# One attention stage: PE's work in a third reordered, and the causal mask of the diagonal maxima added by DVE instead of PE

## The diff under test

The mask matmul of the diagonal maxima pieces (L909) goes; DVE adds a mask, now 512 columns wide in fp32, in the instruction that takes the maximum. Before each such instruction DVE waits for its own last maxima instruction and increments a semaphore. In a third, PE now makes the maxima piece first, then the scores with their mask, then the values; the transposition of the maxima comes first in its third. In each value pair the matmul of the small parts (130 columns) comes ahead of that of the large parts (195 columns). DVE's sums of the outputs move later by a third or two.

```diff
-        mask_q = c.sb("at_mask_q", [P, P], BF16)
+        mask_q = c.sb("at_mask_q", [P, BANK])
+        masked = c.sb("at_masked", [P, 2, BANK], BF16)
+        gate = c.sem("at_gate")
...
-                    out, at = ps_m[(u * M_SLOTS + slot) % 2], i * P - first
-                    diagonal = 0 <= at < last - first
+                    out = ps_m[(u * M_SLOTS + slot) % 2]
                     mm = pe.matmul(out[:, 0:last - first], q_split[:, a, i * P:(i + 1) * P],
-                                   k_twice[:, a, first:last], start=True, stop=not diagonal)
-                    if diagonal:
-                        mm = pe.matmul(out[:, at:at + P], ident16[:, :], mask_q[:, :], start=False, stop=True)
+                                   k_twice[:, a, first:last], start=True, stop=True)
                     mm.then_inc(m_ready, 1)
...
                     mm = pe.matmul(out, k_rest[:, u, keys], q_shift[:, u, first:last], start=False, stop=part > 0)
+                    if part > 0:
+                        mm.then_inc(s_ready, 1)
+
+                def mask_scores(h, p, x):
+                    j, part, first, last, _ = s_pieces[p][x]
                     if part == 0:
-                        mm = pe.matmul(ps_s[slot % 2][:, j * P - first:(j + 1) * P - first], ident16[:, :],
-                                       mask_k[:, :], start=False, stop=True)
-                    mm.then_inc(s_ready, 1)
+                        pe.matmul(ps_s[(p * EACH + x) % 2][:, j * P - first:(j + 1) * P - first], ident16[:, :],
+                                  mask_k[:, :], start=False, stop=True).then_inc(s_ready, 1)
...
-                        pe.matmul(o_tile(i, VCOLS), w_hi[:, p, at:at + P], v_parts[:, u, j, :],
+                        pe.matmul(o_tile(i, VLESS), w_lo[:, p, at:at + P], v_parts[:, u, j, 0:VLESS],
                                   start=opens, stop=False, skip_group_check=True)
-                        mm = pe.matmul(o_tile(i, VLESS), w_lo[:, p, at:at + P], v_parts[:, u, j, 0:VLESS],
+                        mm = pe.matmul(o_tile(i, VCOLS), w_hi[:, p, at:at + P], v_parts[:, u, j, :],
                                        start=False, stop=j == min(i, TPB // 2), skip_group_check=True)
...
                         for x in range(EACH):
-                            scores(h, p, x)
-                            if p == 2 and x == 0:
-                                if late:
-                                    values(*late, x)
-                                if after:
-                                    transposed_maxima(after)
+                            if p == 2 and x == 0 and after:
+                                transposed_maxima(after)
                             if soon:
                                 maxima(soon, (p + 2) % STEPS * EACH + x)
-                            if late and not (p == 2 and x == 0):
+                            scores(h, p, x)
+                            mask_scores(h, p, x)
+                            if late:
                                 values(*late, x)
...
-                    dve.tensor_reduce(mx2[:, u, i, x:x + 1],
-                                      ps_m[(u * M_SLOTS + slot) % 2][:, 0:min(last, (i + 1) * P) - first],
-                                      AX_X, ALU.max).then_inc(m_read, 1)
+                    width = min(last, (i + 1) * P) - first
+                    found = ps_m[(u * M_SLOTS + slot) % 2][:, 0:width]
+                    if last > i * P:
+                        dve.wait_ge(m_read, n * M_SLOTS + slot + 1)
+                        dve.sem_inc(gate, 1)
+                        dve.tensor_tensor_reduce(masked[:, (u * M_SLOTS + slot) % 2, 0:width], found, mask_q[:, BANK - width:BANK], 1.0, -3.0e38,
+                                                 ALU.add, ALU.max, mx2[:, u, i, x:x + 1]).then_inc(m_read, 1)
+                    else:
+                        dve.tensor_reduce(mx2[:, u, i, x:x + 1], found, AX_X, ALU.max).then_inc(m_read, 1)
...
                         join_maxima(after)
-                    if before:
-                        sum_parts(before, 1)
-                    if after:
                         shift_row(after)
                     for x in range(EACH):
                         if after2:
                             maxima(after2, x)
-                        if x < 2 and before:
-                            sum_parts(before, 2 + x)
+                        if x > 0 and before:
+                            sum_parts(before, x)
+                    if before:
+                        sum_parts(before, 3)
```

More of the change, by code:

```diff
@@ L885, in _ @@
                 pool.wait_ge(cleared, 2)
-                pool.affine_select(out=mask_q[:, :], in_=mask_q[:, :], pattern=[[-1, P]], compare_op=ALU.is_ge,
-                                   fill=MASKED, base=0, channel_multiplier=1).then_inc(consts, 1)
+                pool.affine_select(out=mask_q[:, :], in_=mask_q[:, :], pattern=[[-1, BANK]], compare_op=ALU.is_ge,
+                                   fill=MASKED, base=BANK - P, channel_multiplier=1).then_inc(consts, 1)
                 pool.affine_select(out=mask_k[:, :], in_=mask_k[:, :], pattern=[[1, P]], compare_op=ALU.is_ge,
```

## The computation

```python
scores = jnp.einsum('bhqd,bhkd->bhqk', q, kj) * SCALE
causal = j0 + k_off > q_idx
scores = jnp.where(causal[None, None], -jnp.inf, scores)
chunk_max = scores.max(axis=-1, keepdims=True)
new_m = jnp.maximum(m, chunk_max)
...
exp_c = jnp.exp(scores - new_m)
new_s = s * exp_old + exp_c.sum(axis=-1, keepdims=True)
out = out * (s / new_s) * exp_old + jnp.einsum('bhqk,bhkd->bhqd', exp_c / new_s, vj)
```

## Baseline

| what | value |
|---|---|
| time, median of 3 runs | 3385.69 us (3381.33 to 3390.5) |
| profiled execution: time, span | 3390.42 us, 3388.7 us |
| PE, share of the span | 94% |
| DVE, ACT, POOL | 58%, 33%, 40% |
| L875, count | 256 (4 for each of 64 heads) |
| granted PE clock, mean | 0.971 |

### Profiler output for the unedited kernel

One profiled execution on the slowest core, in us unless ns is written; L12 is line 12 of the kernel. 1 busy time (PEld: TensorE's weight loads), 2 busy tenths in 40 slices (PEclk: granted clock), 3 DMA queues, 4 the chain that ended last, 5 costly groups with the idle time before them and its releaser, 6 DMA issues. The chain is left out here.

```text
span 3388.7 us, 56250 instructions
## 1 busy us (share of the span) xinstructions
PE 3171.3 (94%) x19456; PEld 2628.3 (78%) x19456; DVE 1966.5 (58%) x3312; ACT 1104.6 (33%) x1701; POOL 1340.9 (40%) x669
## 2 busy tenths in 40 slices
PE   6999999986999999997899999999993999999997
PEld 4888888865888888886677777777772788888886
DVE  4554545444333333333566666666654888888887
ACT  3222222223212221221577777777762000000000
POOL 2544444431223222321466666666661122222221
PEclk9999999997999999999899999999996999999998
DMA  6444444444333333332666666666645111121111
GB/s 204 172 166 173 174 174 168 156 152 139 112 124 111 109 120 124 118 111 93 161 158 159 158 159 159 159 158 159 161 108 192 53 62 70 60 74 62 68 68 37
DMA packets 253025, 435.95 MB, mean 129 GB/s; under 512 B 83376, under 2 KB 149552, under 8 KB 252720
## 3 DMA queue, kind: packets, MB, share of 16 engines
q1 hardware_dynamic: 176768, 366.61, 36.2%
q10 hardware_dynamic: 71600, 51.91, 4.6%
q0 software_dynamic: 4608, 16.78, 1.3%
HBM read 291.97 MB, written 143.00 MB: 128 GB/s over the span
## 5 line engine op out<-in xcount | busy, mean ns | idle before, releaser
L875 POOL TENSOR_TENSOR at_w_lo<-at_w_full,at_w_hi 128x1152 f16<-128x1152 f32 x256 | 610.1, 2383 | 319.4 <-ACT at_w_hi L860 316.0
L999 DVE TENSOR_REDUCE at_mx<-at_ps_m 128x1 f32<-128x512 f32 (+3 forms) x768 | 420.2, 554 | 242.8 <-PE at_ps_m L909 138.4
L856 ACT ACTIVATE at_w_full<-at_ps_s 128x512 f32<-128x512 f32 (+3 forms) x768 | 372.5, 486 | 277.4 <-PE at_ps_s L933 183.9
L954 PE MATMUL at_ps_o<-at_v_parts,at_w_hi 128*128 128x195 bf16 x2304 | 409.5, 248 | 1.4 <-POOL at_w_lo L875 1.4
L956 PE MATMUL at_ps_o<-at_v_parts,at_w_lo 128*128 128x130 bf16 x2304 | 387.3, 221 | 0.0
L906 PE MATMUL at_ps_m<-at_k_twice,at_q_split 128*128 128x512 f32 (+2 forms) x768 | 310.0, 405 | 24.9 <-DMA at_k_twice<-k_hi_d 21.8
L927 PE MATMUL at_ps_s<-at_q_split,at_k_twice 128*128 128x512 f32 (+2 forms) x768 | 321.8, 419 | 0.2
L70 PE MATMUL pr_ps_q<-pr_xt_hi,pr_w_hi 128*128 128x256 f32 x1024 | 293.8, 287 | 29.4 <-DVE pr_w_lo L666 29.3
L1364 DVE SCALAR_TENSOR_TENSOR ff_vx<-ff_w_raw,ff_w 128x1024 bf16<-128x1024 f32 x256 | 315.3, 1232 | 4.5
L860 ACT ACTIVATE at_w_hi<-at_w_full 128x1152 f16<-128x1152 f32 x256 | 298.1, 1165 | 8.1
L71 PE MATMUL pr_ps_q<-pr_xt_lo,pr_w_hi 128*128 128x256 f32 x1024 | 291.2, 284 | 0.0
(11 more groups left out here) (159 smaller groups left out, 7298.9 us busy)
## 6 DMA issues: line engine op xcount, KB each, us to landing
at_k_twice<-k_hi_d SPq DMA_DIRECT2D x128, 256.0 KB, 5.4
v_parts_d<-kv_cv_parts SPq DMA_DIRECT2D x32, 780.0 KB, 7.0
at_v_parts<-v_parts_d SPq DMA_DIRECT2D x64, 390.0 KB, 3.3
kv_xt_raw<-in_x_t SPq DMA_DIRECT2D x32, 512.0 KB, 6.6
kv_w_raw<-in_ctx_t SPq DMA_DIRECT2D x32, 512.0 KB, 6.9
kv_w_raw<-in_ctx_v SPq DMA_DIRECT2D x32, 512.0 KB, 6.9
k_hi_d<-kv_ck_hi SPq DMA_DIRECT2D x32, 512.0 KB, 3.6
k_lo_d<-kv_ck_lo SPq DMA_DIRECT2D x32, 512.0 KB, 4.5
```

The source lines that it names most:

```text
L856: act.activation(w_full[:, p, at + start:at + last], ps_s[slot % 2][:, start - first:last - first], ACT.Exp, scale=DH ** -0.5).then_inc(w_ ...
L875: pool.tensor_tensor(w_lo[:, p, :], w_full[:, p, :], w_hi[:, p, :], ALU.subtract).then_inc(w_lo_ready, 1)
L954: pe.matmul(o_tile(i, VCOLS), w_hi[:, p, at:at + P], v_parts[:, u, j, :], start=opens, stop=False, skip_group_check=True)
L999: dve.tensor_reduce(mx2[:, u, i, x:x + 1], ps_m[(u * M_SLOTS + slot) % 2][:, 0:min(last, (i + 1) * P) - first], AX_X, ALU.max).then_inc(m_ ...
```

## Timing with the edit

The edit saved 0.85% of the run time.

The changed kernel takes 3355.41 us (3351.77 to 3363.68, 4 runs) against 3386.48 us (3381.33 to 3390.5, 4 runs) of the kernel before on the same chip: 31 us less, a ratio of 0.9915 with a 95% interval of 0.9899 to 0.9931. The forecast was 3307 us, 79 us less, so a good half of the expected gain didn't come, and the time lies 10 us above the range.

A forecast was written before the change was run, and what follows sets the result against it. The prediction took PE to bound the attention stage: 0.48, 0.64 and 0.32 us saved make 1.44 us a head, less 0.2 us for DVE, leaving 1.24 x 64 = 79 us. It forecast 3307 us, range 3282 to 3345.

The forecast's parts named there:

- PE bounds the stage: In the attention stage, PE was taken as the limit, busy 299.25 of 300 us at full clock.
- The 13.95 us a head: Time of one head in the attention stage, reckoned as 300 x 4 / 86 from POOL's instructions.
- The mask matmuls are worth 0.48 us a head: Diagonal mask matmuls of the maxima on PE: eight to a head at 0.06 us each, saved by the change.
- Bare loads of fp32 weights behind a short mask matmul cost 0.64 us a head: Maxima matmuls after the short scores mask on PE: eight pieces a head, 0.08 us each, saved by the change.
- The wider matmul before each third hides 0.32 us a head: Head of each third on PE: fp32 load hides behind 195 columns instead of 130, 0.027 us in each of 12 thirds.
- DVE gives back 0.2 us a head: Masked maxima on DVE lose overlap and PE waits where a bank comes late: 0.2 us a head taken off.
- the way to the slower side: Masked maxima at half the pace make DVE the limit, about 14.2 us a head, 3402 us; chance of slower 0.04.
- The three gains: Mask matmuls, bare fp32 loads and the wider matmul ahead of each third, taken off PE: 1.44 us a head together.

## Looking back

### Why the prediction was wrong

**The main cause.** The change brought 31 us (3386.48 to 3355.41 us) and not the 79 forecast, above all because PE now stands idle before each of 64 transpositions of a head's row maxima, waiting for DVE to join them. The change moved the transposition to the front of its third on PE, ahead of six value matmuls that used to come before it, and gave the last maximum to DVE's slower masked form. PE's work between the last maxima piece and the transposition fell from 1.55 to 0.99 us, while DVE needs 1.44 us (1.30 before) for the joined maxima and the transposition starts 0.13 us later still. The step from the last value matmul to it grew from 0.06 to 0.66 us, and the step out of it from 0.13 to 0.25 us. That is 0.73 us a head, 47 us over 64 heads. With only that third and the next put back in their old order the kernel took 3328.27 us against 3393.40 us before, 65 us less, with steps of 83 and 73 ns around the transposition (one piece of scores more than in the kernel before then stands ahead of it); 83 ns is the plain step of a wide value matmul, so no wait is left. A second run, with the order changed and the mask left to PE, still had 384 ns before it, 0.30 us of it idle against 0.58 us with the whole change. So a little over half of the idle time is due to the position. DVE's later sums are no part of it, as its way to the joined maxima stayed 1.29 us there. Of the rest, 0.15 us is DVE's longer way with the masked form, and 0.13 us is that PE comes sooner without the mask matmul and the bare load behind it.

**PE bounds the stage: right.** It was busy 299.25 of 300 us, and the steps of its matmuls account for the change of the head from 14.11 to 13.55 us. Busy time overstates it a little: recorded durations overlap, and the 0.17 us a head that PE waited for DVE's product of the outputs doesn't show in it. (The 13.95 us a head in the prediction counted POOL instructions that the stretch cuts at its edges as whole; from one transposition to another it is 14.11 us.)

**The mask matmuls are worth 0.48 us a head: right in size.** Their steps summed to 0.53 us, and all of it left PE. But with the mask moved alone the kernel gained only 9 us (3384.44 against 3393.40), since DVE's masked form gave 0.35 us of it back.

**Bare loads of fp32 weights behind a short mask matmul cost 0.64 us a head: right in kind, too large.** (A load is bare when the matmul ahead is too short to hide it.) It is seven places and not eight, because the first maxima piece of a head follows the transposition in both orders and takes 0.33 us in both. In each the fp32 matmul behind the mask was 83 to 85 ns longer than behind a long one (319 against 236 ns for 512 columns). But the mask matmul ahead of it was shorter, 39 ns to the next start instead of 66, which the prediction didn't set against it. The steps of maxima pieces and first scores matmuls fell by 0.63 us, and those of second scores matmuls and score masks, without the wait for DVE's product, rose by 0.23 us: 0.40 us net. The profile has the fp32 weight loads at 188 to 194 ns and those of bf16 or fp16 weights at 95 to 98 ns. The Trainium skill (TensorE: Matmul & The Clock Gate, "Architectural detail: the array is 16× 32×32, not 1× 128×128") says that PE's queue pulls weight loads ahead of matmuls in flight; the loads that start with the matmul before their own agree. Its section "LDWEIGHTS (loading the stationary operand)" goes by columns alone, 107 ns for 128 of them; the trace comes near it for the 16-bit weights and measures 1.8 times that for the fp32 ones, and the measurement decides.

**The wider matmul before each third hides 0.32 us a head: right.** The whole run of steps from the last value pair through the next 512-column fp32 matmul shrank from 427 to 401 ns, which makes 0.31 us in twelve thirds. The value matmuls as a row fell by only 0.18 us, because the wait of the ninth maxima piece, 0.13 us, now falls into that row.

**DVE gives back 0.2 us a head: the step that failed.** It was 0.73 us. The prediction looked for DVE's cost as a loss of overlap, spread over banks that come late, and took DVE's total load (some 10.3 us of 12.5) for the measure. DVE was in fact busy 9.7 us of a head of 13.55, and that says nothing of the wait. Three things in the step were wrong. It passed over the one place where PE needs a result of DVE that was only just asked for, the transposition, though the diff moved it. It misread the semaphore: the added wait asks for the reading of the piece two before, which PE has already waited for, so it never holds DVE, and the text on the change ahead of the prediction, which says that DVE waits for its own last maximum, has the same mistake. No overlap was lost: where its piece has long been ready, a masked maximum starts 83 ns before the recorded end of the instruction ahead of it, as a plain one does. And it took the masked form to cost the same: when DVE stands waiting, a masked maximum starts 219 ns (median) after the recorded end of its matmul, a plain one 38 ns. The read of the accumulator that comes with it takes 83 ns but ends only 8 ns after the operation. The arithmetic itself is no dearer (691 ns for 512 columns, plain 688 ns), so the way to the slower side that the prediction named, a masked form at half the pace, didn't happen.

**The sum.** Measured per head: 0.53 for the masks + 0.40 for the bare loads + 0.31 for the wider matmul + 0.05 that the wait for DVE's product shrank - 0.73 around the transposition = 0.56 us, 36 us over 64 heads, beside 31 us in the medians. The three gains came to 1.24 us and not 1.44. With 0.2 us in place of the 0.73 the same terms would have given 70 us, so the missed wait is 34 us of the miss and the size of the bare loads 15 us; the masks and the shorter wait for DVE's product return some 6 us.

### What to carry to other kernels

When the work of an engine that bounds the kernel is put in a new order, look first for the instructions in it that need an answer from another engine, and count what stands between the question and the use: here PE's work between the last maxima piece and the transposition fell to 0.99 us against the 1.57 us that DVE's answer takes, which cost 47 us, and putting two thirds of twelve back returned 34 of them. Order matmuls so that no short one stands ahead of the load of fp32 weights (0.06 us net for each here), and read such a cost over the whole run of steps, not over one. And cost a fused instruction by when it starts, not by its elements alone: here it started 0.18 us later than the plain one.

### What the runs showed of the hardware beyond that

- The masked maximum appears in the trace as two DVE instructions, the operation and a read of the accumulator of 83 ns (413 pairs in 700 us). The read starts 75 ns before the recorded end of the operation and ends 8 ns after it, so it adds hardly anything to the way. The Trainium skill (Vector Engine (DVE) Microarchitecture Reference, "3.10 State that persists across instructions") lists such a read as how the accumulator's value is fetched; the trace, where it is named DVE_READ_ACCUMULATOR2_ANT, agrees.
- A masked maximum starts 219 ns after the recorded end of its matmul, a plain one 38 ns, in every kernel here that has them. Ahead of the masked one stand a second wait and the increment of an extra semaphore; whether these or the operation itself take the 0.18 us wasn't tried.
- Where PE had waited for the transposition, the next maxima piece started 0.22 us (median) after it, in three kernels; where PE came to it busy, 0.10 us (the kernel before) or 0.04 us (two thirds put back). Why a wait costs this beyond itself isn't shown.
